# A fused eight-core transformer kernel: the first self-attention projected from centred rows instead of normalized ones

## The chip, the cores and the metric

The kernel runs on the eight cores of one Trainium2 chip. Each core works by itself on two of the sixteen sequences (64 tokens each, 128 features), so 128 tokens by 128 features per core, and nothing passes between cores. The time is the device time of the slowest core in microseconds. A core's span runs from its first to its last instruction.

## The reference, cut to what matters

Four layers follow each other: a transformer layer with rotary self- and cross-attention and a feed-forward part, a cross-attention layer with a feed-forward part, a layer that replaces the top ten tokens, and a layer with self-attention, cross-attention and eight experts. The change touches only the head of the first layer:

```python
h = _ln(x, ln1_g, ln1_b)                 # (x - m) / sqrt(v + EPS) * g + b
q = (h @ sa_wq + sa_bq).reshape(Bx, Lx, H, HD) * scale
k = (h @ sa_wk + sa_bk).reshape(Bx, Lx, H, HD)
v = (h @ sa_wv + sa_bv).reshape(Bx, Lx, H, HD)
q = _apply_rope(q, cos[:Lx], sin[:Lx])   # x1*c - x2*s, x2*c + x1*s
k = _apply_rope(k, cos[:Lx], sin[:Lx])
a = _attn(q, k, v, causal=True).reshape(Bx, Lx, E)
```

## The kernel before, in words

All features lie on partitions and all 128 tokens of a core along the free axis; everything but two bf16 helpers is f32. There is no loop over tiles: one core's activations are one 128x128 tile, and the program is a chain of small steps. Nothing schedules it. The order on each engine is the order of the code in that engine's function (sync, gpsimd, scalar, vector, tensor), and the engines meet only at semaphores, so an instruction behind a waiting one waits too.

The head of the program runs like this. SyncE issues the loads one after the other, beginning with `x_first` (L281), `early_sb` (the slot table, cosines and sines, L282), the first layer's value and output weights (L283) and `late_sb` (causal mask and others, L284); ScalarE issues the query and key weights, `cols_sb` (gains and biases) and `ctx_sb` (L400 to L402), then loads its function table (L405). TensorE starts with 12 matmuls on zeros (`keep_warm`, L803). It multiplies the input by the centring matrix (L997); ScalarE squares the result (L418); TensorE sums the squares into the variance in two matmuls, first the epsilon (L834), then the squares (L839), both inside `variance`; ScalarE takes Ln (L412) and Exp (L414), which gives `root`, the reciprocal standard deviation. VectorE makes the normalized rows `feat` (L599, L601). TensorE projects keys and queries from `feat`, each with the weights and with "turned" weights, whose halves of a head are swapped (L1003, L1005, L842, L844). VectorE adds biases and multiplies by cosine and sine, then adds both parts (`rope_biased`, L604 to L606), for keys and then for queries. Keys are spread over slots by ScalarE (L475) and GpSimd (L348). The causal mask is put into the score banks by a matmul of `ident16` with `causal16` (L1017), both cast by VectorE (L681, L682) after a wait for `late_sb`. Then come the first scores (L873):

```python
dve.wait_ge(cols_loaded, 16)
features("sa0", 1)
dve.wait_ge(ident_made, 1)
dve.wait_ge(late_loaded, 16)
v.tensor_copy(ident16[:, :], ident[:, :])
v.tensor_copy(causal16[:, :], table("causal")).then_inc(mask_made, 1)
dve.wait_ge(early_loaded, 16)
dve.wait_ge(k_projected, 1)
rope_biased("sa0", "k", ps_k[:, P:3 * P], rope_k, rope_k[:, 2]).then_inc(keys_roped, 1)
```

After the scores the attention runs through row maxima (L615), subtraction (L621, and L443 on ScalarE), transposes (L961), exponentials (L451), and the matmuls for denominators and outputs (L970), of which the denominators read `late_sb`. All later layers follow in the same manner.

Of the kernel before, what the change touches and what calls it, by code (L numbers as in the profile page):

```python
# [10 lines left out]
ALU = mybir.AluOpType  # L11
ACT = mybir.ActivationFunctionType
# [5 lines left out]
P = 128  # L18
# [53 lines left out]
SMALL = [("sa0", "bo"), ("ca0", "bq"), ("ca0", "bqr"), ("ca0", "bo"), ("ca1", "bq"), ("ca2", "bo"), ("ff0", "f0"), ("ff0", "f1"), ("ff0", "f2"), ("ff0", "f3"),  # L72
         ("sa3", "bq"), ("sa3", "bk"), ("sa3", "bo"), ("ca3", "bq"), ("ca3", "bo")]

COLS = [("sa0", c) for c in ("g", "b", "bq", "bqr", "bk", "bkr", "bv")]
# [19 lines left out]
for _n, _w in (("causal", SEQ), ("ones", 3 * HALF_F), ("fold", SEQ), ("before", SEQ), ("before8", EXPERTS * EXPERTS)):  # L95
    LATE[_n] = (_at, _w)
    _at += _w
# [3 lines left out]
WARM = {"start": 12, "first square": 2, "first root": 8}  # L101
# [5 lines left out]
def build(nc, x_in, ctx_in, weights, w2t_in, mlp_w, moe_w1, moe_w2, moe_b2, router_w, cols, moe_cols, early, late, out):  # L107
    with ExitStack() as ctx:
# [42 lines left out]
        rope_q, rope_k = (sb(f"rope_{k}", [P, 3, SEQS_CORE, SEQ]) for k in "qk")  # L151
# [56 lines left out]
        k_turned, q_turned, ca0_turned = sem("k_turned"), sem("q_turned"), sem("ca0_turned")  # L208
# [61 lines left out]

        def angles(name):
            return table(name).rearrange("p (o q) -> p o q", o=1).broadcast_to([P, SEQS_CORE, SEQ])
# [32 lines left out]
        def _(pool):  # L305
# [10 lines left out]
            for tile, base, fill, made in ((centre, centre_base, 1.0 - 1.0 / D, centre_made), (ident, ident_base, 1.0, ident_made)):  # L316
                pool.affine_select(out=tile[:, :], in_=base[:, :], compare_op=ALU.not_equal, fill=fill, base=0,
                                   pattern=[[-1, P]], channel_multiplier=1).then_inc(made, 1)
            pool.wait_ge(qk_loaded, 16)
            pool.tensor_copy(as_halves(turned_weight("sa0", "q")), turned(weight("sa0", "q"))).then_inc(q_turned, 1)  # L320
            pool.memset(values[:, :, :, :, :].rearrange("p a b t f -> p (a b t f)"), 0.0).then_inc(zeros_made, 1)
# [23 lines left out]

            pool.wait_ge(early_loaded, 16)
            pool.wait_ge(keys_roped, 1)
            pool.tensor_tensor(keys[:, 0, :, ACT_SLOTS:SLOTS, :], spread(rope_k[:, 2].rearrange("p s q -> p (s q)"), SLOTS - ACT_SLOTS), slots(ACT_SLOTS), ALU.mult).then_inc(keys_pool_spread, 1)  # L348
# [50 lines left out]
        def _(act):  # L399
            act.dma_start(w_sb[:, 0:2, :], weights[:, 0:2, :]).then_inc(qk_loaded, 16)  # L400
            act.dma_start(cols_sb[:, :], cols).then_inc(cols_loaded, 16)
# [18 lines left out]
            def place_values(name, ps):  # L420
                act.wait_ge(v_projected, VALUED.index(name) + 1)
                if name == "sa0":
                    act.wait_ge(zeros_made, 1)
# [37 lines left out]
            act.wait_ge(sums_made, 1)  # L461
            square(1)
            take_root("sa0")
            act.wait_ge(qk_loaded, 16)
            nc.scalar.copy(as_halves(turned_weight("sa0", "k")), turned(weight("sa0", "k"))).then_inc(k_turned, 1)
            act.wait_ge(cols_loaded, 16)
            act.wait_ge(early_loaded, 16)

            act.wait_ge(small0_made, 1)
# [3 lines left out]
            act.wait_ge(keys_roped, 1)  # L473
            for t in range(ACT_SLOTS):
                ins = nc.scalar.activation(keys[:, 0, :, t, :], rope_k[:, 2], ACT.Copy, scale=table("slot")[:, t:t + 1])  # L475
            ins.then_inc(keys_act_spread, 1)
# [86 lines left out]
        def _(dve):  # L563
# [95 lines left out]

            def rank_tokens():  # L660
                dve.wait_ge(tokens_copied, 1)
# [13 lines left out]
            v.memset(eps_col[:, :], LN_EPS).then_inc(sums_made, 1)  # L675

            dve.wait_ge(cols_loaded, 16)
# [582 lines left out]
```

## Time and profile before

| what | us |
|---|---|
| median of 3 runs | 91.60 (90.94 to 91.74) |
| the profiled execution | 90.39 |
| span of its slowest core, core 1 | 88.2 |
| shortest span (core 3) | 87.5 |
| busy on core 1: PE / ScalarE / VectorE / GpSimd | 78.4 / 47.7 / 43.2 / 19.9 |

The profiled execution's time is 2.2 us above the slowest core's span, and 1.21 us below the median of the runs shown. Busy shares are averages over the whole span; here only the first eighth of it is changed.

### The profile page before, as it was taken

How to read it: one execution, taken by the hardware profiler on the slowest of the kernel's cores; microseconds unless marked ns; L12 is line 12 of the kernel's file. 1: busy time of each engine (PE TensorE's matmuls, PEld its weight loads, DVE VectorE, ACT ScalarE, POOL GpSimd, SP SyncE). 2: the span in 40 equal slices, each digit the busy share in tenths (PEclk: the TensorE clock that was granted, in tenths of full speed). 3: DMA queues.
4: the chain of work that ended last, by engine and by line, in shares of the span. 5: the costliest groups of instructions: out<-in, count | busy, mean ns of one | idle time of the engine just before them, and what ended most of it. 6: DMA issues, size and time to landing. Idle time of an engine off the chain costs nothing.

```text
span 88.2 us, 2485 instructions; the slowest of 8 cores (87.5 to 88.2 us)
## 1 busy us (share of the span) xinstructions
PE 78.4 (89%) x1006; PEld 62.0 (70%) x1006; DVE 43.2 (49%) x148; ACT 47.7 (54%) x145; POOL 19.9 (23%) x39
## 2 busy tenths in 40 slices
PE   6997799788999998989879797999899899999980
PEld 4557568565789983758648573777467699998980
DVE  2014697646673336561397549863765255211220
ACT  0540656431736961796757232913361888885750
POOL 3270635870007037007003920002000000000000
PEclk9999999999999999999999999999999999999999
DMA  0889999999997100000000000000000000000001
GB/s 21 142 237 306 310 261 296 286 313 364 312 357 305 59 7 0 0 7 0 0 0 0 7 0 0 0 7 0 0 0 7 0 0 0 0 0 7 0 0 33
DMA packets 2907, 8.04 MB, mean 91 GB/s; under 512 B 712, under 2 KB 1616, under 8 KB 2640
## 3 DMA queue, kind: packets, MB, share of 16 engines
q1 hardware_dynamic: 2464, 7.66, 28.2%
q10 hardware_dynamic: 432, 0.23, 0.9%
q8 instruction: 8, 0.13, 0.6%
q14 instruction: 3, 0.02, 0.1%
HBM read 7.82 MB, written 0.07 MB: 89 GB/s over the span
## 4 chain that ended last, share of the span: by engine, by line
PE 63%; DVE 17%; DMA 7%; ACT 3%; issue 3%; POOL 2%; SPq 1%; DVEq 0%
PE ps_s L1119 8%; PE ps_s L961 8%; DMA late_sb<-in_late 7%; PE ps_s L970 6%; DVE row_max L615 5%; PE ps_k L1129 4%; PE ps_q L1129 4%; PE ps_s L873 3%; PE ps_k L839 2%; PE ps_s L861 2%; PE ps_x L817 2%; PE ps_x L826 2%; DVE shifted L621 2%; DVE rden L645 2%; PE ps_q L842 2%
## 5 line engine op out<-in xcount | busy, mean ns | idle before, releaser
L552 ACT ACTIVATE hid_e<-ps_s,moe_cols_sb 128x128 f32<-128x128 f32 x32 | 11.4, 367 | 3.0 <-PE ps_s L1119 1.0
L1119 PE MATMUL ps_s<-feat,moe_sb 128*128 128x128 f32 x64 | 12.0, 277 | 0.3 <-DVE feat L601 0.3
L961 PE MATMUL ps_s<-ident,shifted 128*128 128x128 f32 x48 | 9.3, 292 | 2.3 <-DVE shifted L621 2.1
L443 ACT ACTIVATE shifted<-ps_s,row_max 128x64 f32<-128x64 f32 x24 | 5.6, 315 | 9.8 <-DVE row_max L615 9.8
L615 DVE TENSOR_REDUCE row_max<-ps_s 128x4 f32<-128x256 f32 x24 | 9.0, 416 | 3.2 <-PE ps_s L873 3.2
L451 ACT ACTIVATE probs_t<-ps_s 128x256 f32<-128x256 f32 x24 | 8.7, 386 | 3.0 <-PE ps_s L961 3.0
L1119 PEld LDWEIGHTS ps_s<-feat,moe_sb 128*128 128x128 f32 x64 | 9.5, 192 | 0.6 <-DVE feat L601 0.6
L405 ACT ACT_TABLE_LOAD x6 | 7.7, 1283 | 2.2 <-issue 2.1
L645 DVE RECIPROCAL rden<-ps_s 128x64 f32<-128x64 f32 x11 | 6.1, 558 | 4.5 <-PE ps_s L970 4.4
L961 PEld LDWEIGHTS ps_s<-ident,shifted 128*128 128x128 f32 x48 | 5.2, 144 | 4.3 <-DVE shifted L621 3.1
L873 PE MATMUL ps_s<-keys,queries 32*64 32x256 f32 x96 | 6.5, 384 | 1.3 <-DVE queries L606 0.5
L803 PE MATMUL ps_s<-zeros 128*32 128x256 bf16 x37 | 6.4, 328 | 0.9 <-POOL zeros L314 0.9
L621 DVE TENSOR_TENSOR shifted<-ps_s,row_max 128x256 f32<-128x256 f32 x18 | 6.9, 413 | 0.0
L418 ACT ACTIVATE squares<-ps_x 128x128 f32<-128x128 f32 x6 | 1.7, 278 | 9.1 <-PE ps_x L826 8.0
L1129 PE MATMUL ps_q<-moe_sb,hid_e 128*128 128x128 f32 x32 | 6.3, 278 | 0.0
L1129 PE MATMUL ps_k<-moe_sb,hid_e 128*128 128x128 f32 x32 | 5.9, 280 | 0.0
L873 PEld LDWEIGHTS ps_s<-keys,queries 32*64 32x64 f32 x96 | 3.4, 131 | 3.4 <-ACT keys L475 0.8
L335 POOL TENSOR_SCALAR stream_next<-stream,cols_sb 128x128 f32<-128x128 f32 x3 | 1.8, 606 | 16.7 <-DVE stream L577 16.7
L803 PEld LDWEIGHTS ps_s<-zeros 128*32 128x32 bf16 x37 | 3.7, 112 | 2.3 <-POOL zeros L314 0.9
L970 PE MATMUL ps_s<-probs_t,late_sb 128*32 128x64 f32 x192 | 5.2, 225 | 0.0
L970 PE MATMUL ps_s<-probs_t,values 128*32 128x64 f32 x192 | 4.9, 219 | 0.0
L1129 PEld LDWEIGHTS ps_q<-moe_sb,hid_e 128*128 128x128 f32 x32 | 4.9, 192 | 0.0
(214 smaller groups left out, 149.9 us busy)
## 6 DMA issues: line engine op xcount, KB each, us to landing
moe_sb<-in_moe_w SPq DMA_DIRECT2D x2, 2048.0 KB
w_sb<-in_weights SPq DMA_DIRECT2D x4, 320.0 KB, 10.0
mlp_sb<-in_mlp_w SPq DMA_DIRECT2D x2, 512.0 KB, 9.1
w2t_sb<-in_w2t SPq DMA_DIRECT2D x1, 256.0 KB, 6.2
w_sb<-in_weights SPq DMA_DIRECT2D x1, 256.0 KB, 8.6
w_sb<-in_weights SPq DMA_DIRECT2D x1, 192.0 KB, 5.1
late_sb<-in_late SPq DMA_DIRECT2D x1, 152.0 KB, 6.0
w_sb<-in_weights ACTq DMA_DIRECT2D x1, 128.0 KB, 3.0
```

Source lines behind the costliest of these rows:

```text
L405: nc.scalar.preload_act_table_set(name)
L451: nc.scalar.activation(probs_t[:, b], both, ACT.Exp, scale=SCALE).then_inc(probs_ready, 1)
L552: nc.scalar.activation(hid_e[:, e % 2, c, :], ps_s[:, c, 0:P], ACT.Gelu, bias=moe_cols_sb[:, i:i + 1]).then_inc(expert_active, 1)
L615: v.tensor_reduce(row_max[:, b], scores[b % STRIPS], AX_X, ALU.max, negate=(b == ACT_BANK)).then_inc(row_max_ready, 1)
L621: v.tensor_tensor(shifted[:, b].rearrange("p (t k) -> p t k", t=SLOTS), scores[b % STRIPS], most, ALU.subtract).then_inc(shift_done, 1)
L645: v.reciprocal(rden[:, s], ps_s[:, s * STRIPS, 0:SEQ]).then_inc(den_inverted, 1)
L803: mm(bank[0:BLOCK_F, WARM_N:2 * WARM_N], zeros16[:, :].broadcast_to([P, BLOCK_F]), zeros16[:, :].broadcast_to([P, WARM_N]), start=True, st ...
L873: ins = mm(ps_s[h * SEQ:(h + 1) * SEQ, s * STRIPS + g, 0:SLOTS * SEQ], queries[r, s], keys[r, a, s].rearrange("p t k -> p (t k)"), start=n ...
L961: ins = nc.tensor.transpose(ps_s[:, b, at:at + HALVES * SEQ], shifted[:, b, j * BLOCK:(j + 1) * BLOCK], ident[:, :])
L970: ins = mm(ps_s[k * BLOCK_F:(k + 1) * BLOCK_F, s * STRIPS + (what is not None), 0:SEQ], cells[:, h * HALF_F:h * HALF_F + BLOCK_F], probs_t ...
L1119: mm(ps_s[:, c, 0:P], moe1_sb[:, e, c * P:(c + 1) * P], feat[:, :], start=True, stop=True).then_inc(expert_hidden, 1)
L1129: ins = mm(ps_e[e % 2][:, 0:D], hid_e[:, e % 2, c, :], moe2_sb[:, e, c, :], start=(c == 0), stop=(c == CH - 1))
```

## The change

1. Keys and queries of the first self-attention are projected from `centred_sb`, the centred rows times the gain (copied by VectorE once the squares are read), instead of from `feat`. `root` is multiplied into the cosines and sines (`rooted_angles`, 128x256), and one multiplication of 128x256 makes both rotary products (`rope_first`).
2. The layer norm's shift and the biases become per-feature constants: four matmuls of one column each (`ps_u[:, 0:4]`), added to the stored biases by VectorE (`small_sb`), then multiplied by cosine and sine on ScalarE, four activations. A reduction over four parts (128x512 to 128x128) on VectorE adds products and bias parts.
3. The epsilon's matmul of the variance (`open_variance`) moves ahead of the wait for the input.
4. Matmuls on zeros: 8 instead of 12 at the start, 4 instead of 8 later, and 2 new ones.
5. `feat` is now made by GpSimd (for the values only). The turned key weights move from ScalarE to GpSimd; GpSimd's zeroing of `values` is cut in two halves around them.
6. Loads: the causal mask moves from `late_sb` to `early_sb` (196 instead of 132 columns); `early_sb` and `cols_sb` change queues; `late_sb` goes behind the next layer's weights, and TensorE waits for it only ahead of the first denominators.
7. On ScalarE the copies of the folded output weights go behind the spreading of the keys; on TensorE the mask, the values and the fold change places.

```diff
-for _n, _w in (("slot", SLOTS), ("cos", SEQ), ("sin", SEQ)):
+for _n, _w in (("slot", SLOTS), ("cos", SEQ), ("sin", SEQ), ("causal", SEQ)):
-WARM = {"start": 12, "first square": 2, "first root": 8}
+WARM = {"start": 8, "first square": 2, "first biases": 2, "first root": 4}
...
             sp.dma_start(x_first[:, :], x_in).then_inc(x_loaded, 16)
-            sp.dma_start(early_sb[:, :], early).then_inc(early_loaded, 16)
+            sp.dma_start(cols_sb[:, :], cols).then_inc(cols_loaded, 16)
             sp.dma_start(w_sb[:, 2:5, :], weights[:, 2:5, :]).then_inc(w_loaded["sa0"], 16)
+            sp.dma_start(w_sb[:, 5:10, :], weights[:, 5:10, :]).then_inc(w_loaded["ca0"], 16)
             sp.dma_start(late_sb[:, :], late).then_inc(late_loaded, 16)
-            sp.dma_start(w_sb[:, 5:10, :], weights[:, 5:10, :]).then_inc(w_loaded["ca0"], 16)
...
+            pool.memset(zeros_first, 0.0).then_inc(zeros_made, 1)
             pool.wait_ge(qk_loaded, 16)
-            pool.tensor_copy(as_halves(turned_weight("sa0", "q")), turned(weight("sa0", "q"))).then_inc(q_turned, 1)
+            for which in "kq":
+                pool.tensor_copy(as_halves(turned_weight("sa0", which)), turned(weight("sa0", which))).then_inc(sa0_turned, 1)
+            pool.memset(zeros_last, 0.0).then_inc(zeros_made, 1)
...
+            pool.wait_ge(first_copied, 1)
+            pool.wait_ge(root_ready, 1)
+            pool.tensor_tensor(feat_a[:, :], centred_sb[:, :], root[:, :], ALU.mult).then_inc(pool_feat_a, 1)
+            pool.wait_ge(pool_feat_a, 1)
+            pool.wait_ge(cols_loaded, 16)
+            pool.tensor_scalar(feat[:, :], feat_a[:, :], col("sa0", "b"), None, ALU.add).then_inc(feat_ready, 1)
...
-            act.dma_start(cols_sb[:, :], cols).then_inc(cols_loaded, 16)
+            act.dma_start(early_sb[:, :], early).then_inc(early_loaded, 16)
...
-            nc.scalar.copy(as_halves(turned_weight("sa0", "k")), turned(weight("sa0", "k"))).then_inc(k_turned, 1)
...
+            act.wait_ge(first_biases, 1)
+            for parts, b in ((rope_k, "bk"), (rope_q, "bq")):
+                nc.scalar.activation(parts[:, 2], angles("cos"), ACT.Copy, scale=small("sa0", b))
+                nc.scalar.activation(parts[:, 3], angles("sin"), ACT.Copy, scale=small("sa0", b + "r")).then_inc(first_biases_roped, 1)
...
+            def rope_first(n, ps, parts, dst):
+
+                v.tensor_tensor(parts[:, 0:2], ps.rearrange("p (t s q) -> p t s q", t=2, s=SEQS_CORE), rooted_angles[:, :, :, :], ALU.mult).then_inc(first_products, 1)
+                dve.wait_ge(first_products, n + 1)
+                dve.wait_ge(first_biases_roped, n + 1)
+                return v.tensor_reduce(dst, parts[:, 0:4].rearrange("p t s q -> p (s q) t"), AX_X, ALU.add)
...
             dve.wait_ge(cols_loaded, 16)
-            features("sa0", 1)
-            dve.wait_ge(ident_made, 1)
-            dve.wait_ge(late_loaded, 16)
-            v.tensor_copy(ident16[:, :], ident[:, :])
+            dve.wait_ge(squared, 1)
+            v.tensor_scalar(centred_sb[:, :], ps_centred, col("sa0", "g"), None, ALU.mult).then_inc(first_copied, 1)
+            dve.wait_ge(early_loaded, 16)
             v.tensor_copy(causal16[:, :], table("causal")).then_inc(mask_made, 1)
-            dve.wait_ge(early_loaded, 16)
+            dve.wait_ge(first_smalls, 2)
+            first = COLS.index(("sa0", "sbk"))
+            v.tensor_tensor(small_sb[:, 0:4], ps_u[:, 0:4], cols_sb[:, first:first + 4], ALU.add).then_inc(first_biases, 1)
+            wait_root("sa0")
...
+            open_variance()
             pe.wait_ge(centre_made, 1)
             pe.wait_ge(x_loaded, 16)
             mm(ps_centred, centre[:, :], x_first[:, :], start=True, stop=True).then_inc(centred_ready, 1)
             keep_warm(WARM["first square"], ps_s[:, 3])
-            variance("sa0")
+            close_variance("sa0")
+            keep_warm(WARM["first biases"], ps_s[:, 3])
+            pe.wait_ge(cols_loaded, 16)
+            pe.wait_ge(qk_loaded, 16)
+            mm(ps_u[:, 0:1], weight("sa0", "k"), col("sa0", "b"), start=True, stop=True)
+            mm(ps_u[:, 2:3], weight("sa0", "q"), col("sa0", "b"), start=True, stop=True).then_inc(first_smalls, 1)
+            pe.wait_ge(sa0_turned, 2)
+            mm(ps_u[:, 1:2], turned_weight("sa0", "k"), col("sa0", "b"), start=True, stop=True)
+            mm(ps_u[:, 3:4], turned_weight("sa0", "q"), col("sa0", "b"), start=True, stop=True).then_inc(first_smalls, 1)
```

On TensorE, from the start of the program to the projections of the first attention, the order before is this (`zeros` is the operand of the matmuls on zeros, `ps_k<-squares` the variance):

```order
L803 MATMUL ps_s<-zeros 32x256 x11
L997 MATMUL ps_x<-x_first,centre 128x128 [waits x_loaded,centre_made,sums_made]
L803 MATMUL ps_s<-zeros 32x256 x2
L834 MATMUL ps_k<-eps_col,mean_of 128x128
L839 MATMUL ps_k<-squares,mean_of 128x128 [waits squared]
L803 MATMUL ps_s<-zeros 32x256 x8
L1003 MATMUL ps_k<-feat,w_sb 128x128 [waits feat_ready,qk_loaded]
L1005 MATMUL ps_k<-feat,turned_sb 128x128 [waits k_turned]
L842 MATMUL ps_q<-feat,w_sb 128x128 [waits q_turned]
```

The same stretch of the changed kernel, with its own line numbers:

```order
L838 MATMUL ps_s<-zeros 32x256 x7
L867 MATMUL ps_k<-eps_col,mean_of 128x128 [waits sums_made]
L1042 MATMUL ps_x<-x_first,centre 128x128 [waits x_loaded,centre_made]
L838 MATMUL ps_s<-zeros 32x256 x2
L875 MATMUL ps_k<-squares,mean_of 128x128 [waits squared]
L838 MATMUL ps_s<-zeros 32x256 x2
L1048 MATMUL ps_u<-cols_sb,w_sb 128x1 [waits qk_loaded,cols_loaded]
L1049 MATMUL ps_u<-cols_sb,w_sb 128x1
L1051 MATMUL ps_u<-cols_sb,turned_sb 128x1 [waits sa0_turned]
L1052 MATMUL ps_u<-cols_sb,turned_sb 128x1
L1054 MATMUL ps_s<-centred_sb,w_sb 128x128 [waits first_copied]
```

The epsilon's matmul now stands ahead of the wait for the input, four one-column matmuls stand between the variance and the projections, and the projections no longer wait for `feat`.

On VectorE, from the first features to the queries, the order before is this:

```order
L599 SCALAR_TENSOR_TENSOR feat_a<-ps_x,cols_sb,root 128x128 [waits root_ready,cols_loaded]
L601 TENSOR_SCALAR feat<-feat_a,cols_sb 128x128 [waits feat_a_ready]
L681 CAST ident<-ident 128x128 [waits late_loaded,ident_made]
L682 CAST causal<-late_sb 128x64
L604 SCALAR_TENSOR_TENSOR rope_k<-ps_k,cols_sb,early_sb 128x128 [waits k_projected,early_loaded]
L605 SCALAR_TENSOR_TENSOR rope_k<-ps_k,cols_sb,early_sb 128x128
L606 TENSOR_TENSOR rope_k<-rope_k 128x128 [waits dve_chain]
```

In the changed kernel the same stretch reads:

```order
L708 TENSOR_SCALAR centred_sb<-ps_x,cols_sb 128x128 [waits squared,cols_loaded]
L710 CAST causal<-early_sb 128x64 [waits early_loaded]
L713 TENSOR_TENSOR small_sb<-ps_u,cols_sb 128x4 [waits first_smalls]
L716 TENSOR_TENSOR rooted_angles<-early_sb,root 128x256 [waits root_ready]
L681 TENSOR_TENSOR rope_k<-ps_s,rooted_angles 128x256 [waits k_projected,angles_rooted]
L684 TENSOR_REDUCE rope_k<-rope_k 128x128 [waits first_biases_roped,first_products]
L681 TENSOR_TENSOR rope_q<-ps_q,rooted_angles 128x256 [waits q_projected]
L684 TENSOR_REDUCE queries<-rope_q 128x128 [waits first_biases_roped,first_products]
```

The wait for `late_sb` is gone from this row of instructions; the wait for the one-column matmuls (`first_smalls`) stands ahead of the wait for `root`.

## Rows read from the trace of the kernel before

**Rows 1.** Spans and granted clock by core.

```profile
core 1: 88.2 us, clock 1.000
core 7: 88.1 us, clock 1.000
```

**Rows 2.** The chain that ended last, core 1: start, length (us), what.

```profile
0.73 0.37 SPq L281
...
2.09 6.02 DMA late_sb<-in_late
...
9.93 0.37 DVE queries L606
10.43 0.66 PE ps_s L873 x8
...
14.96 0.41 PE ps_s L970 x16
```

**Rows 3.** Timeline of core 1: start, length (us), engine, line, instruction, idle before.

```profile
0.88 2.74 PE L803 MATMUL ps_s<-zeros 128*32 128x256 bf16 x12 [0.88 <-POOL zeros L314]
...
3.66 0.77 PE L997 MATMUL ps_x<-x_first,centre 128*128 128x128 f32 x2
...
4.53 0.28 ACT L418 ACTIVATE squares<-ps_x 128x128 f32<-128x128 f32 x1 [1.13 <-PE ps_x L997]
...
4.90 0.49 PE L834 MATMUL ps_k<-eps_col,mean_of 128*128 128x128 f32 x2
...
5.22 0.39 PE L839 MATMUL ps_k<-squares,mean_of 128*128 128x128 f32 x2
...
5.54 1.06 PE L803 MATMUL ps_s<-zeros 128*32 128x256 bf16 x8
5.64 0.28 ACT L412 ACTIVATE logs<-ps_k 128x128 f32<-128x128 f32 x1 [0.84 <-PE ps_k L839]
...
5.95 0.31 ACT L414 ACTIVATE root<-logs 128x128 f32<-128x128 f32 x1
...
8.38 0.28 PE L892 MATMUL ps_x<-cols_sb,w_sb 128*128 128x1 f32 x2
...
8.49 0.30 PEld L1012 LDWEIGHTS ps_u<-ctx_sb,centre 128*128 128x128 f32 x2
...
8.78 0.26 ACT L470 ACTIVATE small_sb<-ps_x,cols_sb 128x1 f32<-128x1 f32 x1 [2.33 <-PE ps_x L892]
...
9.41 0.69 ACT L475 ACTIVATE keys<-rope_k,early_sb 128x128 f32<-128x128 f32 x2 [0.21 <-DVE rope_k L606]
```

**Rows 4.** DMA issues of core 1, the input: KB each, us from issue to landing.

```profile
x_first<-in_x SPq DMA_DIRECT2D x1, 64.0 KB, 2.8
```

**Rows 5.** Groups by shape, core 1: busy us, mean ns of one, idle before.

```profile
L615 DVE TENSOR_REDUCE row_max<-ps_s 128x4 f32<-128x256 f32 x24 | 9.0, 416 | 3.2 <-PE ps_s L873 3.2
L621 DVE TENSOR_TENSOR shifted<-ps_s,row_max 128x256 f32<-128x256 f32 x18 | 6.9, 413 | 0.0
...
L712 DVE COPY w2c_sb<-ps_q 128x512 f32<-128x512 f32 x1 | 0.7, 681 | 0.0
...
L632 DVE TENSOR_TENSOR small_sb<-ps_x,cols_sb 128x3 f32<-128x3 f32 x2 | 0.3, 150 | 0.0
```

**Rows 6.** Timeline of TensorE on core 7, and its landing of the input.

```profile
4.28 0.61 PE L803 MATMUL ps_s<-zeros 128*32 128x256 bf16 x2
4.82 0.80 PE L834 MATMUL ps_k<-eps_col,mean_of 128*128 128x128 f32 x2
5.41 0.63 PE L839 MATMUL ps_k<-squares,mean_of 128*128 128x128 f32 x2
5.97 1.50 PE L803 MATMUL ps_s<-zeros 128*32 128x256 bf16 x8
...
10.41 0.45 PE L873 MATMUL ps_s<-keys,queries 32*64 32x256 f32 x4
...
DMA to landing us min/median/max: 2.2/2.2/2.2
```

More of the change, by code:

```diff
@@ L94 @@
 _at = 0
-for _n, _w in (("causal", SEQ), ("ones", 3 * HALF_F), ("fold", SEQ), ("before", SEQ), ("before8", EXPERTS * EXPERTS)):
+for _n, _w in (("ones", 3 * HALF_F), ("fold", SEQ), ("before", SEQ), ("before8", EXPERTS * EXPERTS)):
     LATE[_n] = (_at, _w)
@@ L149, in build @@
         feat_a, feat = sb("feat_a", [P, P]), sb("feat", [P, P])
-        rope_q, rope_k = (sb(f"rope_{k}", [P, 3, SEQS_CORE, SEQ]) for k in "qk")
+        rope_q, rope_k = (sb(f"rope_{k}", [P, 5, SEQS_CORE, SEQ]) for k in "qk")
+        rooted_angles = sb("rooted_angles", [P, 2, SEQS_CORE, SEQ])
         queries_a = sb("queries_a", [P, SEQS_CORE, SEQ])
@@ L269, in slots, with both @@
             return table("slot")[:, first:SLOTS].rearrange("p (o b q) -> p o b q", o=1, q=1).broadcast_to([P, SEQS_CORE, SLOTS - first, SEQ])
+        def both(ap):
+            return ap.rearrange("p (o q) -> p o q", o=1).broadcast_to([P, SEQS_CORE, SEQ])
         def angles(name):
@@ L460, in _ @@
             load_set("natural_log_exp_and_others")
-            act.wait_ge(sums_made, 1)
             square(1)
             take_root("sa0")
-            act.wait_ge(qk_loaded, 16)
-            nc.scalar.copy(as_halves(turned_weight("sa0", "k")), turned(weight("sa0", "k"))).then_inc(k_turned, 1)
             act.wait_ge(cols_loaded, 16)
             act.wait_ge(early_loaded, 16)
+            act.wait_ge(first_biases, 1)
+            for parts, b in ((rope_k, "bk"), (rope_q, "bq")):
+                nc.scalar.activation(parts[:, 2], angles("cos"), ACT.Copy, scale=small("sa0", b))
+                nc.scalar.activation(parts[:, 3], angles("sin"), ACT.Copy, scale=small("sa0", b + "r")).then_inc(first_biases_roped, 1)
+            act.wait_ge(keys_roped, 1)
+            for t in range(ACT_SLOTS):
+                ins = nc.scalar.activation(keys[:, 0, :, t, :], rope_k[:, 4], ACT.Copy, scale=table("slot")[:, t:t + 1])
+            ins.then_inc(keys_act_spread, 1)
             act.wait_ge(small0_made, 1)
@@ L471, in _ @@
             nc.scalar.copy(woc_sb[:, 0, :], fold_b).then_inc(woc_act_copied, 1)
[L473 to L476, printed above, removed]
             place_values("sa0", ps_u[:, P:2 * P])
@@ L828, in join_heads, with open_variance, close_variance @@
                     mm(ps_stream, weight(name, "o"), heads, start=True, stop=True).then_inc(stream_ready, 1)
[L830 to L833 removed]
+            def open_variance():
                 mm(ps_variance, mean_of[:, :], eps_col[:, :].broadcast_to([P, P]), start=True, stop=False)
+            def close_variance(name):
                 if name == "ca1":
@@ L839, in variance @@
                 mm(ps_variance, mean_of[:, :], squares[:, :], start=False, stop=True).then_inc(variance_ready, 1)
+            def variance(name):
+                if name == "ff0":
+                    pe.wait_ge(biases_ready, 1)
+                open_variance()
+                close_variance(name)
             def project_queries(w, src, w_turned=None):
@@ L1017, in _ @@
                 mm(ps_s[:, b, 0:SLOTS * SEQ], ident16[:, :], later, start=True, stop=False)
+            pe.wait_ge(w_loaded["sa0"], 16)
+            pe.wait_ge(feat_ready, 1)
+            project_values("sa0", feat, ps_u[:, P:2 * P])
+            fold_output("sa0", fold_b)
+            fold_bias("sa0", "bo", 0).then_inc(small0_made, 1)
             pe.wait_ge(keys_act_spread, 1)
```

63 lines of the change are left out of this document (34 added, 29 removed).

## The prediction, written before the result was known

> **What bounds the kernel now.** I read the spans of the cores first, then the chain of waits on the slowest core, then the timeline of the head of the program, and at last the same stretch on another core.
>
> The cores are nearly alike: core 1 takes 88.2 us and core 7 88.1 us [rows 1]. The reader is to see in the chain that it begins with a load: `late_sb` takes 6.02 us from 2.09 us on, so lands at 8.11. VectorE's casts and both rotary steps hang on it, the queries end at 10.30, and the first scores start at 10.43 [rows 2]. From the scores' start to the end of the span it is 88.2 - 10.43 = 77.8 us on core 1 and 88.1 - 10.41 = 77.7 us on core 7 [rows 1, 2, 6]. So everything behind the first scores is one chain of fixed length, and each hundred nanoseconds by which the scores of the slowest core move, moves the end by as much. The change works ahead of this point only; what it does behind it has slack, as shown below. I therefore forecast the start of the first scores and add the rest unchanged.
>
> Ahead of it the chain is: input landed, centring matmul 3.66, squares 4.53 to 4.81, variance in two matmuls 4.90 and 5.22, Ln 5.64, Exp 5.95 to 6.26 [rows 3].
>
> One more thing has to be seen there: TensorE begins at half rate. The granted clock prints 1.000 for every core [rows 1], but on core 1 the first 12 matmuls on zeros take 2.74 us, 0.23 each, and the 8 later ones 1.06 us, 0.13 each [rows 3]: the lower level (1.2 GHz) first, the upper (2.4 GHz) later. Core 7 is still low in its variance (0.59 from one matmul to the next, against 0.32 on core 1), and its 8 zeros take 1.50 us, in between: its clock rises within them, near 6.9 us [rows 3, 6].
>
> **The change part by part.** All on the profiled execution (90.39 us, 2.2 above its span), core 1 first.
>
> *Start.* The centring matmul waits for the input, issued at 0.73 and landed 2.8 later, at about 3.5 [rows 2, 4]. Four zeros fewer therefore bring nothing on core 1; it stays at 3.66. The epsilon's matmul fits into the gap: 8 zeros end at 0.88 + 8 x 0.23 = 2.7, and one f32 matmul at half rate takes 0.59 [rows 3, 6].
>
> *Variance.* The squares end at 4.81 and the closing matmul starts at 4.90, where the epsilon's stood. Ln came 0.42 after the start of the last variance matmul (5.22 to 5.64), so now at 5.32, and `root` ends at 5.94 instead of 6.26: 0.32 gained [rows 3].
>
> *The biases on TensorE.* This is the new late arrival. After the closing matmul come 2 zeros and 4 one-column matmuls. From 5.22 (the next slot, as before), 2 zeros take 0.26 and 0.1 for the change of type, so the first one-column matmul stands at 5.58. One such matmul takes as long as its weights: 0.11 from 8.38 to the next load at 8.49 for its second half, 0.22 in all [rows 3]. The fourth starts at 5.58 + 3 x 0.22 = 6.24; the reader of such a result started 0.40 after (8.38 to 8.78) [rows 3]. VectorE therefore adds the biases at 6.64, and only then looks at `root`, which has been there for 0.7 us. Ln and Exp are hidden behind the biases, not the other way round. A one-column matmul at half rate isn't in the trace: between 0.22 (no slower) and 0.59 (a full f32 matmul of core 7); I take 0.44, twice the fast one.
>
> *VectorE.* Small addition 0.15, angles of 128x256 0.41, a link of 0.04, products of keys 0.41 (the projections, two more slots of 0.22 behind 6.46, are there by then), link 0.04, reduction, the same two for the queries, 0.14 to the scores as now (10.30 to 10.43 [rows 2]). The 0.41 is the subtraction of 128x256, 413 ns [rows 5]. The reduction over 512 elements in steps isn't in the trace. The nearest row is the copy of 128x512, 681 ns; a reduction of 256 takes 416 ns [rows 5], so 0.42 is a lower end and twice that, 0.83, an upper one. I take 0.68. Sum: 0.15 + 0.41 + 0.04 + 0.41 + 0.04 + 0.68 + 0.41 + 0.04 + 0.68 + 0.14 = 3.00. Scores start at 6.64 + 3.00 = 9.64, against 10.43: 0.79 earlier (0.5 to 1.3 by the reduction's ends).
>
> *ScalarE.* Two bias parts as two scaled copies, 0.69 [rows 3], from 6.84 to 7.53; the first reduction starts at 7.69. The queries' parts end at 8.2, wanted at 8.8. This cover is thin, 0.16: if the copies were 0.2 slower, the scores would be as much later, no more. The spreading of the keys (0.69 after 8.37) ends at 9.1, ahead of the queries at 9.5; the folded weights behind it are read only after the first scores.
>
> *GpSimd.* It now makes `feat`; only the values read it, and the score matmuls come later. Its two swaps follow the weights' landing by far less than the 2 us until they are read. I cost both at nothing; if the cover went, TensorE would stall ahead of the scores one for one.
>
> *Loads.* `late_sb` is wanted at the denominators, 4.5 us behind the scores (14.96 [rows 2]); it lay there at 8.11, and the 320 KB let ahead of it would have to take over 5 us to matter. The mask now comes with `early_sb`, second on ScalarE's queue, and is read at about 5.3; `cols_sb`, second on SyncE's, at 4.9. The input, first on its queue, lands at 3.5 [rows 2, 4], so they have 1.8 and 1.4 us more; what either is later than that, the scores are later too.
>
> *Core 7.* Its input lands 2.2 after issue, at 2.9 [rows 6]; with 8 zeros and the epsilon done at 3.3, it centres at about 3.3 instead of 3.55, so the closing matmul starts at 4.82 - 0.25 = 4.57. Then at half rate 0.56 to the zeros, 0.54 for two of them (4.28 to 4.82), first one-column matmul at 5.67, the others at 6.11, 6.55 and, the clock then rising, 6.95; + 0.40 + 3.00 = 10.35, against 10.41 [rows 6]. Here the change gives 0.06, because the work it puts between variance and rotary step stands on TensorE in the stretch at half rate.
>
> **Sum.** The slowest core sets the time. If no core's clock rises later than core 1's, the gain is 0.79; if one rises as late as core 7's, it is 10.43 - 10.35 = 0.08. Which cores are late differs, as far as one execution shows; I take the middle, 0.4, off the median: 91.6 - 0.4 = 91.2 (90.0 for an execution like the profiled one).
>
> **The rivals.**
>
> *More: the loads were worse in the timed runs.* The runs shown span 0.8 us and lie above the profiled one. Before hangs on a load that lands at 8.11, and a later landing is passed on in full; the changed kernel waits for loads that come much earlier. If the runs lost a further 0.4 there, the gain is 0.79 + 0.4: 90.4. For it: the chain of waits. Against: on core 7 the scores are as late as on core 1 without a load in their way.
>
> *Nothing: the biases replace the wait.* Some core in nearly each execution is as late as core 7. Then the one-column matmuls stand where `late_sb` stood: 0.0 to 0.1 gained, 91.5.
>
> *Slower: fewer zeros, later clock.* The start has 8 zeros instead of 12 and a gap while the input is awaited; 4 of 8 are gone behind the variance; one-column matmuls keep the array nearly empty. If a core's clock then rises only after about 8.5 us, the fourth one-column matmul starts at 6.99, the projections of the keys run at 0.44 to 0.59 each and are there near 8.8 instead of 8.0, and from there it is 2.4 to the scores: 11.2, 0.75 after before's, 92.3. It decides from the point where the clock of the latest core rises behind some 7.3 us. For it: core 7 is near that already. Against: TensorE still has something to do for most of the stretch. The Trainium skill speaks against the change here: "TensorE: Matmul & The Clock Gate", Part 1, says that the throttled state is the default and that activity releases it. By that rule, taking activity away can only hold the rise or delay it. The trace agrees that the kernel begins low and rises under the zeros.
>
> **How the numbers follow.** The forecast's case (gain 0.1 to 0.85) has 0.57, more 0.18, nothing 0.15, slower 0.10. One per cent, 0.9 us, is about what a measurement of this kernel tells from no change. Faster by over that: most of the second case and the edge of the first, 0.22. Slower by over that: if the half rate holds still further into the masks and values, 0.06. Within: 0.72. The range goes from the second case, 90.3, to just short of the slower case, 92.1.
>
> **What would show it.** In the changed profile: the closing variance matmul directly after the squares, with Ln some 0.3 earlier; VectorE idle ahead of the bias addition with TensorE named, while `root` is done; the reduction near 0.68; scores on a core with an early clock near 9.6, on a late one above 10.2; the same 77.7 us behind them; no wait for `late_sb`. Wrong would be: the scores waiting for ScalarE's parts or GpSimd's `feat`, a reduction above 0.9, the rest after the scores changed by more than 0.2, or half rate beyond 7.5 us.

## The result, and the profile after

The changed kernel takes 95.16 us (median of 4 executions, 93.83 to 97.51), the kernel before 91.27 (4 executions, 90.45 to 91.74). The ratio is 1.045, with an interval of 1.0391 to 1.0509: slower by 4 to 5 per cent, where no measurable change was forecast. The profiled execution took 95.21. Ratios with an interval leave out the executions over 1.5 per cent above the kernel's fastest and the disturbed ones, in which all cores of one die show a granted clock of 0.85 to 0.93; where a kernel's executions fall into two groups, median and range are given instead.

The first view is the list of spans and granted clocks by core, the one of [rows 1].

```profile
core 0: 88.3 us, clock 1.000
core 1: 91.0 us, clock 1.000
core 2: 88.3 us, clock 1.000
core 3: 91.6 us, clock 0.995
core 4: 90.5 us, clock 1.000
core 5: 93.2 us, clock 1.000
core 6: 88.2 us, clock 1.000
core 7: 91.8 us, clock 0.997
```

Three cores are where all were before; five are 2 to 5 us longer, and which cores are late, and how many (four to six), differs from one execution to the next. So two things are to be explained: why five cores are late, and why three gained nothing.

The late ones first. This is the timeline of TensorE on core 5 with VectorE's last reduction (start, length, engine, line, instruction, count), to be laid beside [rows 3, 6].

```profile
3.39 0.77 PE L1042 MATMUL ps_x<-x_first,centre 128*128 128x128 f32 x2
...
4.62 0.80 PE L875 MATMUL ps_k<-squares,mean_of 128*128 128x128 f32 x2
...
5.89 0.59 PE L1048 MATMUL ps_u<-cols_sb,w_sb 128*128 128x1 f32 x2
...
6.34 0.56 PE L1049 MATMUL ps_u<-cols_sb,w_sb 128*128 128x1 f32 x2
...
7.19 0.57 PE L1052 MATMUL ps_u<-cols_sb,turned_sb 128*128 128x1 f32 x2
...
9.04 0.63 PE L886 MATMUL ps_q<-centred_sb,turned_sb 128*128 128x128 f32 x2
...
9.60 1.04 PE L838 MATMUL ps_s<-zeros 128*32 128x256 bf16 x4
...
10.77 1.05 DVE L684 TENSOR_REDUCE queries<-rope_q 128x128 f32<-128x512 f32 x1
...
11.16 1.06 PE L1065 MATMUL ps_s<-causal,ident 128*128 128x256 bf16 x4
...
12.78 0.80 PE L925 MATMUL ps_x<-centre,w_sb 128*128 128x128 f32 x2
...
13.72 1.98 PE L915 MATMUL ps_s<-keys,queries 32*64 32x256 f32 x16
...
16.97 0.37 PE L934 MATMUL ps_x<-cols_sb,turned_sb 128*128 128x1 f32 x2
...
19.40 0.43 PE L1014 MATMUL ps_s<-probs_t,late_sb 128*32 128x64 f32 x16
```

Read the lengths, not the printed clock: four zeros take 1.04 here, as long as eight at the upper level (1.06 in [rows 3]), and the scores take 1.98. TensorE is at its lower level (1.2 GHz) until nearly 17 us, though there is hardly a gap in its row from 0.88 on. On core 5 the queries are ready at 11.82 (the last reduction starts at 10.77 and takes 1.05), but the scores start at 13.72: TensorE is still busy with its own zeros, context, mask, values and fold at half rate, work that had slack before. Against [rows 2], the scores are 13.72 - 10.43 = 3.29 later. From the scores to the first denominators it is 19.40 - 13.72 = 5.68 here and 14.89 - 10.43 = 4.46 on core 1 before, 1.22 more, again half rate. The row of core 1 before:

```profile
14.89 0.43 PE L970 MATMUL ps_s<-probs_t,late_sb 128*32 128x64 f32 x16
```

With about 0.4 at the end, below, that is 4.9 of the 5.0 us between the two slowest cores.

The same lengths, read on all eight cores, tell when the clock rises: before 5.0 us on the three early cores (0, 2 and 6), that is ahead of the one-column matmuls, and between 10.3 (core 4) and 17 us (core 5) on the five late ones. On none does it rise in between. On the cores of the kernel before it rises between 4.5 and 6.9 us.

Now a core whose clock rises early. Core 2, VectorE with the TensorE and ScalarE rows that it waits for (the last bracket is idle time and what ended it):

```profile
4.30 0.49 PE L875 MATMUL ps_k<-squares,mean_of 128*128 128x128 f32 x2
...
4.82 0.28 ACT L430 ACTIVATE logs<-ps_k 128x128 f32<-128x128 f32 x1 [0.58 <-PE ps_k L875]
...
5.04 0.38 PE L1048 MATMUL ps_u<-cols_sb,w_sb 128*128 128x1 f32 x2
5.13 0.31 ACT L432 ACTIVATE root<-logs 128x128 f32<-128x128 f32 x1
...
5.73 0.36 PE L1052 MATMUL ps_u<-cols_sb,turned_sb 128*128 128x1 f32 x2
...
6.13 0.16 DVE L713 TENSOR_TENSOR small_sb<-ps_u,cols_sb 128x4 f32<-128x4 f32 x1 [0.93 <-PE ps_u L1052]
...
6.41 0.40 ACT L486 ACTIVATE rope_k<-early_sb,small_sb 128x128 f32<-128x128 f32 x1 [0.97 <-DVE small_sb L713]
...
6.75 0.42 DVE L681 TENSOR_TENSOR rope_k<-ps_s,rooted_angles 128x256 f32<-128x256 f32 x1
...
7.21 1.03 DVE L684 TENSOR_REDUCE rope_k<-rope_k 128x128 f32<-128x512 f32 x1
...
8.16 0.41 DVE L681 TENSOR_TENSOR rope_q<-ps_q,rooted_angles 128x256 f32<-128x256 f32 x1
...
8.61 1.04 DVE L684 TENSOR_REDUCE queries<-rope_q 128x128 f32<-128x512 f32 x1
...
9.80 1.09 PE L915 MATMUL ps_s<-keys,queries 32*64 32x256 f32 x16 [0.39 <-DVE queries L684]
```

The chain is the one forecast: `root` is done at 5.44, VectorE waits for the biases until 6.13, ScalarE's parts stay hidden. But from the bias addition to the scores it is 3.67 instead of 3.00, and two reductions of 1.03 account for it. The scores start at 9.80 (10.05 and 9.89 on cores 0 and 6), 0.4 to 0.6 ahead of core 1's 10.43 [rows 2], and yet the span is 88.3. The gain is carried to the last store: it is issued at 85.67 here and at 86.20 on core 1 before. From there to the end it is 2.6 against 2.0. The DMA view of the last microseconds of core 2 (40 slices from 85.4 to 92):

```profile
GB/s 0 0 0 0 0 50 37 255 81 12 9 3 0 0 0 0 0 0 0 0 0 0 0 0 0 0 0 50 0 0 0 0 0 0 0 0 0 0 0 0
...
q14 instruction: 2, 0.02, 1.0%
issues: line engine op xcount, KB each, median us to landing
out<-mix SPq DMA_DIRECT2D x1, 64.0 KB, 2.3
```

A packet of the instruction queue (the 50 in the sixth slice) falls between the store's issue and its data. So it does on all eight cores of the changed kernel, 0.66 to 0.70 behind the issue, with the first data at 0.8; on the cores of the kernel before it starts 1.13 to 1.52 behind the issue, when most of the data have started (the last by 1.22).

### The profile page after: what moved, and what is told of

Read it like the earlier page. It is cut to its first block, busy times and chain, and to the rows that moved or that the text cites. A ratio compares the mean times of both kernels' runs of the same rounds, so it can differ in the third digit from the quotient of the medians.

```text
span 93.2 us, 2500 instructions; the slowest of 8 cores (88.2 to 93.2 us)
## 1 busy us (share of the span) xinstructions
PE 84.3 (90%) x1008; PEld 66.2 (71%) x1008; DVE 45.9 (49%) x147; ACT 49.0 (53%) x148; POOL 21.1 (23%) x43
## 4 chain that ended last, share of the span: by engine, by line
PE 76%; DVE 13%; ACT 3%; issue 3%; POOL 2%; DVEq 0%; POOLq 0%
PE ps_s L1172 8%; PE ps_s L1003 8%; PE ps_s L1014 5%; PE ps_s L838 4%; PE ps_k L1182 4%; DVE row_max L634 4%; PE ps_q L1182 4%; PE ps_s L915 4%; PE ps_k L875 3%; PE ps_k L867 2%; PE ps_s L903 2%; PE ps_x L852 2%; PE ps_q L884 2%; PE ps_x L861 2%; DVE rden L664 2%
## 5 line engine op out<-in xcount | busy, mean ns | idle before, releaser
L915 PE MATMUL ps_s<-keys,queries 32*64 32x256 f32 x96 | 7.4, 427 | 0.8 <-ACT queries L549 0.4
L596 DVE TENSOR_TENSOR stream<-ps_u,stream_next 128x128 f32<-128x128 f32 x8 | 2.3, 289 | 5.2 <-PE ps_u L1126 2.3
## 6 DMA issues: line engine op xcount, KB each, us to landing
w_sb<-in_weights SPq DMA_DIRECT2D x4, 320.0 KB, 10.1
```

Source lines behind the costliest of these rows:

```text
L915: ins = mm(ps_s[h * SEQ:(h + 1) * SEQ, s * STRIPS + g, 0:SLOTS * SEQ], queries[r, s], keys[r, a, s].rearrange("p t k -> p (t k)"), start=n ...
```

## The experiments

Three theories. A: fewer zeros hold TensorE at the lower level. B: the nearly empty one-column matmuls do. C: the added work (the reduction above all) costs what is lost. Every kernel computes the whole reference. The table counts, over the timed executions, the late cores, whose span is above 89.9 us (in the kernel before, 0 of 584 in 73 undisturbed executions beside these), and those above 92. The late cores of the table stand on both dies, most of them at a granted clock of 0.99 to 1.0 (the lowest 0.96).

```
                                     us, median (range)       late cores, of them > 92
changed kernel                       95.16 (93.83-97.51)      20 of 32,  5
e1  changed, zeros as before         95.03 (91.84-95.14)       6 of 32,  6
e2  changed, wide bias matmuls       92.88 (92.43-93.29)      16 of 32,  0
e5  e1 and e2 together               93.47 (93.22-93.58)       5 of 32,  0
e6  e5, additions for the reduction  92.85 (91.20-92.89)       5 of 32,  0
e8  e6, epsilon behind the centring  92.50 (91.49-92.54)       7 of 32,  0
e9  e8, zeros ahead of the biases    92.92 (91.53-93.10)       5 of 32,  0
e3  before, 8 and 4 zeros            95.15 (92.57-95.62)      21 of 32, 13
e10 before, 8 zeros at the start     91.46 (91.08-92.00)       0 of 80,  0
e11 before, 4 zeros behind variance  95.47 (90.35-95.57)       7 of 32,  4
e14 the same again                   92.69 (90.40-95.64)       8 of 80,  6
e13 e11 and 2 f32 matmuls            90.54 (90.39-91.70)       0 of 80,  0
```

**e1 and e3: the zeros alone, both ways.** e1 puts the zeros of before into the changed kernel, e3 those of the changed kernel into the one before:

```diff
-WARM = {"start": 8, "first square": 2, "first biases": 2, "first root": 4}
+WARM = {"start": 12, "first square": 2, "first biases": 2, "first root": 8}
```
```diff
-WARM = {"start": 12, "first square": 2, "first root": 8}
+WARM = {"start": 8, "first square": 2, "first root": 4}
```

Expected of e1: 

> The changed kernel with before's matmuls on zeros (12 at the start, 8 behind the projections, the 2 new ones kept). Theory A, the zeros taken away leave TensorE at half rate beyond 10 us on most cores: the spans come back below 89 us on all cores, 91.0 to 91.8 us. Theory B, the four one-column matmuls are what holds it there: several spans stay above 90 us, 93.5 to 95.5 us. Theory C, the added work itself costs the time, whatever the rate: 95 us as it is.

Expected of e3: 

> The kernel before with only the zeros of the change (8 at the start, 4 behind the variance). Theory A: the half rate lasts on some cores, above 92.5 us and spans above 89.5 us. Theory B and theory C: within 0.4 us of the kernel before, since only idle time on TensorE grows.

e3 alone costs what the whole change costs: 95.15. So A is enough in the kernel before. In the changed kernel e1 brings most cores back (88.7 to 89.4 in its profile) but leaves six at 92.7 to 93.1, in three of four executions, so that the median stays where it was: A is not all. The zeros have a price too: with twelve of them ahead of the epsilon's matmul, the centring starts at 4.14 on the cores of e1's profile, against 3.28 on the early cores of the changed kernel. e1 puts back the zeros at the start and those behind the projections at once; which of them count in the changed kernel was not tried.

**e2 and e5: bias matmuls of 128 columns.**

```diff
-            mm(ps_u[:, 0:1], weight("sa0", "k"), col("sa0", "b"), start=True, stop=True)
+            mm(ps_u[:, 0:P], weight("sa0", "k"), col("sa0", "b").broadcast_to([P, P]), start=True, stop=True)
...
```

Expected of e2: 

> The changed kernel with the four one-column matmuls made 128 columns wide (same weights, the shift repeated along the columns; VectorE reads one column of each), at the same issue time by their weight loads. Theory A (zeros): still above 93.5 us, spans above 90 us. Theory B (one-column matmuls): the rate rises by about 8 us on every core, 91.0 to 92.2 us. Theory C: 95 us as it is.

Expected of e5: 

> The changed kernel with both: before's 12 and 8 zeros, and the four one-column matmuls 128 columns wide. Theory A+B (either one alone keeps some cores at half rate; together they are the whole loss of the clock): no core above 90 us, 91.2 to 91.8 us in every run, so still 0.7 to 1.2 slower than before for the work of the new chain. If something else of the change holds the rate down as well: runs of 93 us and more remain.

e2: ratio to before 1.0199 (1.0119 to 1.0279); e5: 1.0308 (1.023 to 1.0386), so the runs of 93 us remain and A and B together are not the whole loss. With wide matmuls no core reaches 92, with or without the zeros; the late ones of e5 stand at 91.2 to 91.5, those of e1 at 92.7 to 93.1. B holds as a second part: one column instead of 128 makes a late core later. The traces agree: on three cores of e2 (4, 5 and 7) the clock rises near 7 us, within the wide matmuls, where it rises on no core of the changed kernel or of e1. The zeros govern how many cores are late (from 20 to 6 of 32 with narrow matmuls, from 16 to 5 with wide ones), the width how late they are.

**e10 and e11: which zeros.** One of the two numbers each, in the kernel before ("start": 8, or "first root": 4).

Expected of e10: 

> The kernel before with 8 instead of 12 zeros at the start alone. If the gap while the input is awaited is what holds the rate down in e3_fewer: 92.5 to 95.5 us. If the four zeros behind the variance are: within 0.4 us of before.

Expected of e11: 

> The kernel before with 4 instead of 8 zeros behind the variance alone. If these hold the rate down in e3_fewer: 92.5 to 95.5 us. If the four at the start do: within 0.4 us of before. If only both together do, both this and e10_start8 are within 0.4 us of before.

e10: ratio 1.0037 (1.0 to 1.0073), no late core. e11: its best execution is as fast as before, 90.35, and the others have a core at 93. Alone, the four zeros taken away behind the variance make late cores and the four at the start make none. But the start is not without effect. In e10's profile the clock rises between 7.2 and 10.1 us on all eight cores (before: 4.5 to 6.9), with spans of 88.2 to 89.3, and with both sets gone 21 of 32 cores are late (e3), against 15 of 112 in e11 and its repetition e14. TensorE on a late core of e11:

```profile
6.17 1.04 PE L803 MATMUL ps_s<-zeros 128*32 128x256 bf16 x4
7.83 0.76 PE L1003 MATMUL ps_k<-feat,w_sb 128*128 128x128 f32 x2 [0.62 <-DVE feat L601]
8.38 0.64 PE L1005 MATMUL ps_k<-feat,turned_sb 128*128 128x128 f32 x2
...
12.67 1.98 PE L873 MATMUL ps_s<-keys,queries 32*64 32x256 f32 x16
14.59 0.80 PE L879 MATMUL ps_x<-gained_sb,centre 128*128 128x128 f32 x2
```

On this core the clock did not rise within the four zeros. A gap of 0.62 follows, where before's zeros ran until `feat` was there, and then a row of matmuls, f32 for the most part, at half rate until about 19.6 us.

**e13, e14, e15: what the four zeros did.** e14 is e11 again. e13 adds two f32 matmuls behind its four zeros; e15 makes the four 512 columns wide.

```diff
             keep_warm(WARM["first root"], ps_s[:, 3])
+            for _ in range(2):
+                mm(ps_s[:, 3, WARM_N:WARM_N + P], mean_of[:, :], eps_col[:, :].broadcast_to([P, P]), start=True, stop=True)
```

Expected of e13: 

> The kernel before with four zeros behind the variance in place of eight, and then two f32 matmuls of 128 columns (four instructions, 0.22 us apart at the upper clock), so that TensorE is at work for about as long as with eight zeros. If time at work is what counts: no core at 93 us, 91.3 us as before. If f32 matmuls don't do what zeros do: executions of about 95 us with one to three cores at 93, as with four zeros alone.

Expected of e14: 

> The control: four zeros behind the variance and nothing in place of the other four. Most executions about 95 us with one or two cores near 93, as in the first run of it; if all executions are near 90.5 to 91.5, that run was chance and the four zeros explain nothing.

Expected of e15: 

> The kernel before with four zero matmuls of 512 columns behind the variance in place of eight of 256. If columns (time at work on bfloat16) count: 91.3 us as before, no late core. If the number of instructions counts: about 95 us, as with four.

e13: ratio 1.0011 (0.9964 to 1.0057), no late core in 80, against 8 of 80 for e14 on the same chip, there in six of ten executions. e15: 90.98 to 91.03, ratio 1.0051 (1.0031 to 1.0071), no late core in its three undisturbed executions, which are few: four of e14's ten have none either. So in the kernel before the fill need not be bfloat16 (e13), and fewer and longer matmuls seem to do as well (e15): what the two share with the kernel before is that TensorE is at work for most of the time until `feat` comes. Whether the work counts or the closed gap was not told apart, and e13's effect stands on these counts, as no core of its profile rises behind the first four. On core 1 the clock rises within them and the rest only closes the gap:

```profile
5.97 0.95 PE L803 MATMUL ps_s<-zeros 128*32 128x256 bf16 x4
6.85 0.71 PE L1002 MATMUL ps_s<-eps_col,mean_of 128*128 128x128 f32 x4
7.62 0.46 PE L1005 MATMUL ps_k<-feat,w_sb 128*128 128x128 f32 x2
```

**e6 and e16: the reduction and the last store.** e6 is e5 with two additions in the reduction's place; e16 is e5 with two small fills on VectorE early on.

```diff
-                return v.tensor_reduce(dst, parts[:, 0:4].rearrange("p t s q -> p (s q) t"), AX_X, ALU.add)
+                link(v.tensor_tensor(parts[:, 0:2], parts[:, 0:2], parts[:, 2:4], ALU.add))
+                return v.tensor_tensor(dst, parts[:, 0], parts[:, 1], ALU.add)
```
```diff
             v.tensor_copy(ident16[:, :], ident[:, :])
+            link(v.memset(own_junk[:, :], 0.0))
+            link(v.memset(rank_junk[:, :], 0.0))
```

Expected of e6: 

> The same as e5_both, and the reduction over four parts (1.03 us each in the changed kernel's trace, twice on the way to the scores) written as two additions (0.42 and 0.29 us and a link). If the strided reduction is what makes the new chain longer than forecast: 0.5 to 0.6 us below e5_both, 90.6 to 91.2 us. If the scores wait for something else by then (ScalarE's parts, the spreading of the keys): less than 0.2 below it.

Expected of e16: 

> The changed kernel with the zeros and wide bias matmuls (as in the run of both) and the reduction kept, and two small fills more on VectorE in the first microseconds, so that its program has two instructions and two waits more, as with the two additions. If the length of VectorE's program moves the last store, its issue to the end takes 1.9 to 2.0 us as with the additions; if the reduction itself does it, 2.4 to 2.5 us as before the fills.

VectorE on core 7 of e6:

```profile
7.90 0.43 DVE L684 TENSOR_TENSOR rope_k<-rope_k 128x256 f32<-128x256 f32 x1
8.36 0.29 DVE L685 TENSOR_TENSOR rope_k<-rope_k 128x128 f32<-128x128 f32 x1
...
9.02 0.67 DVE L684 TENSOR_TENSOR rope_q<-rope_q 128x256 f32<-128x256 f32 x1
9.73 0.34 DVE L685 TENSOR_TENSOR queries<-rope_q 128x128 f32<-128x128 f32 x1
```

It is 0.75 for the keys (7.90 to 8.65) instead of 1.03, and 1.05 for the queries (9.02 to 10.07), where GpSimd spreads the keys at the same time: 0.3 gained in all, half of what was expected. The early cores in the profile of e6 are 88.0 to 88.6, against 88.9 to 89.5 of e5, and the larger part of that is the last store: from its issue to the end it is 2.3 to 2.7 us on all cores of the changed kernel, e1, e2 and e5, and 1.9 to 2.0 in e6. In e16, which keeps the reduction, it is 1.91 to 2.0 on all cores. So the reduction is not the cause: what e6 and e16 have in common is a VectorE program that is longer by two instructions. In both the instruction packet starts 0.2 to 0.5 ahead of the store's issue. On all 32 cores of the four slow-store profiles it starts 0.65 to 0.70 behind it, just ahead of the data, and on those of the kernel before, where the store takes 1.9 to 2.0, at 1.13 or later. That it delays the store when it falls just ahead of the data fits all of them, but was not tried by itself.

**e8, e9, e17: late cores with as many zeros as before.** e8 moves epsilon's matmul behind the centring in place of two zeros; e9 puts eight zeros ahead of the bias matmuls and two behind the projections; e17 makes the eight fourteen.

```diff
-WARM = {"start": 12, "first square": 2, "first biases": 8, "first root": 2}
+WARM = {"start": 12, "first square": 2, "first biases": 14, "first root": 2}
```

Expected of e8: 

> e6_adds with the epsilon's matmul behind the centring matmul, in place of the two zeros there, so that it delays neither. Centring at 3.55 again instead of about 4.0, and scores 0.3 to 0.4 earlier than in e6_adds if the rate is up by then: 90.2 to 90.9 us. If the rate comes later for it (theory A): runs above 92 us.

Expected of e9: 

> e8_centre_first with the eight zeros ahead of the bias matmuls instead of behind the projections (8 and 2 instead of 2 and 8), so that the first 7 us have as many zeros as in the kernel before. Theory D, the zeros (bf16, back to back) raise the clock and the f32 matmuls with a weight load each do less for it, wide or not: no core rises after 8 us, no span above 89.8, 91.0 to 91.8 us in every run, with the biases 0.6 to 1.3 later. If f32 matmuls do as much: late cores with spans above 90 remain as in e8_centre_first, 92.5 us or more by the later biases.

Expected of e17: 

> The changed kernel with two additions, wide bias matmuls and epsilon's matmul behind the centring, and fourteen zeros in place of eight between the variance and the bias matmuls. Six zeros more take 0.65 us at the upper clock, all of it on the way to the scores on early cores, so spans of 89.0 to 89.8. If an unbroken stretch of zeros ahead of the f32 matmuls is what raises the clock: no core at 90.7 or above, about 91.8 us. If late cores are as frequent as with eight (5 of 32): 93.3 us median.

e8: ratio 1.0171 (1.0088 to 1.0253); e9: 1.0119 (1.0035 to 1.0204), which leaves out two of its four executions, 93.1 and 93.09; e17: 93.45 us, 1.0277 (1.0199 to 1.0356), with 8 of 32 cores above 90.5 where its early ones are at 89.0 to 90.2. TensorE on a late core of e17:

```profile
5.58 3.17 PE L839 MATMUL ps_s<-zeros 128*32 128x256 bf16 x14
8.68 0.79 PE L1048 MATMUL ps_u<-cols_sb,w_sb 128*128 128x128 f32 x2
9.27 0.42 PE L1049 MATMUL ps_u<-cols_sb,w_sb 128*128 128x128 f32 x2
```

All fourteen zeros run at the lower level, and the clock rises at about 9.3, behind them. A longer stretch of zeros ahead of the f32 matmuls does not cure the late cores: that theory (D in the expectation of e9) falls. With the zeros back, the matmuls wide, the additions in and the epsilon moved, e8 still takes 92.50 against 90.47 for before on its chip; these 2 us are the late cores that remain, which no run explains.

**e4, e7, e12: the load part alone, and a faster kernel?** e4 is the kernel before with the mask in the early tables, so that only the denominators wait for `late_sb`. e7 also drops the two zeros between centring and variance; e12 is e7 again on another chip.

```diff
-            dve.wait_ge(late_loaded, 16)
...
+                if name == "sa0":
+                    pe.wait_ge(late_loaded, 16)
...
-            keep_warm(WARM["first square"], ps_s[:, 3])
```

Expected of e4: 

> The kernel before with the causal mask in the early tables, so that the rotary steps no longer wait for the late tables (TensorE waits for them ahead of the first denominators). If that load set the time of the slowest core, 0.3 to 0.8 us faster; if other cores are as late without it, as core 7 was, 0.0 to 0.3 us faster. Theories A, B and C say nothing on it.

Expected of e7: 

> e4_mask_early (the kernel before with the mask in the early tables) without the two zeros between the centring matmul and the variance, so that the epsilon's matmul no longer stands behind them. If the clock is as before: the variance is there 0.2 to 0.4 earlier and the scores too, 0.2 to 0.4 us below e4_mask_early. Theory A: even two zeros fewer leave some cores at half rate longer, runs above 91.8 us become more frequent.

Expected of e12: 

> e7_no_zeros_square once more, with more rounds: the load and the epsilon's matmul freed, nothing added. 0.3 to 1.0 per cent faster than the kernel before, 89.8 to 90.4 us; if the first result was luck of the clock, the interval includes 1.

e4: 90.95, ratio 0.9999 (0.9944 to 1.0054). In its profile three cores start the scores at 9.55 to 9.61 and one at 10.34: behind the wait for the load stood the clock of the latest core. Its early cores are ahead of the changed kernel's (9.80 to 10.05): beside the load, the rest of the change gained an early core nothing. e7: 89.98 (89.93 to 91.52, 10 executions), ratio 0.9927 (0.988 to 0.9975). e12: ratio 0.9932 (0.9884 to 0.998), but here 8 of 12 executions have a core at 88.8 to 89.4, which the ratio partly leaves out; the median of all is 91.35, against 91.23 for before. By the ratio it is 0.7 per cent faster than the kernel before; over all executions of that chip it is not.

## Why the prediction was wrong

**The step that failed** is the weight and the price of the clock. The sum for a late core let the clock rise near 6.95 us, as on core 7 before, though of the eight zeros within which it had risen there only two stand in that place now; in the changed profile it rises on no core between 5.0 and 10.3 us. The rival "fewer zeros, later clock" had a chance of 0.10 and a price of 0.75 us; it was what happened, at five times the price. Two pieces of its reckoning failed. "TensorE still has something to do for most of the stretch" was the argument against it: core 5 shows a row nearly without gaps that stays at 1.2 GHz to 17 us, so a busy row is no pledge of the upper level. And the price assumed that VectorE stays the last to arrive. Its first part held: the projections of the keys are there at 8.93 on core 5, for 8.8 in the price. But the queries then come at 11.82, the scores wait 1.9 us longer for TensorE's own queue at half rate, and behind the scores half rate costs 1.22 more.

The cause is shown in part. Fewer zeros make late cores in the kernel before (e3, e11, e14) and more zeros make fewer of them in the changed one (e1); one-column matmuls make late cores later (e2, e5). In the kernel before, filling the time of the four zeros takes the late cores away (e13). In the changed kernel the four stand behind the projections instead of ahead of them, so that this result does not carry over by itself. Which core is late is open, and so is why one in six or so stays late in the changed kernel with the zeros put back: neither the place nor the length of the zeros cured it (e8, e9, e17). A run without the bias matmuls on TensorE, the largest piece of new work there, was not made.

"TensorE: Matmul & The Clock Gate" of the Trainium skill, Part 1, has the throttled state as the default, released by activity. The trace agrees in direction, 20 of 32 cores late with fewer zeros, but not in core 5, which is at work nearly without a gap and yet stays at the lower level to 17 us; there the measurement decides. In the forecast the direction was weighed too lightly.

**The reduction** was mis-sized: 1.03, above the upper bound of 0.83; two of them cost 0.70 more than the sum has. The bound took twice the contiguous reduction of 256 for one of 512 in steps. On core 2 this hardly shows, by luck: the scores are only 0.16 behind the sum's 9.64, as its input landed 2.3 after the issue (2.8 on the sum's core) and its clock rose before 4.3 us, so that the biases were added at 6.13 instead of 6.64. "VectorE: DVE Perf Modes" of the Trainium skill, in its rules for kernel authors, calls `tensor_reduce` the slowest of the engine's operations and says to consider restructuring; two additions in place of each were 0.3 us faster here, both taken together.

**The rest behind the scores** was to stay at 77.7 us. On the early cores it did up to the last store; that took 0.4 to 0.6 longer. With the reduction this took the early cores' whole gain: 88.3, 88.3 and 88.2, where the sum had 0.79 less than 88.2. C, with the store, is therefore true of the early cores, while the late ones set the time.

**What held.** The closing matmul stands directly behind the squares, and Ln 0.52 behind it (0.42 forecast). `root` is ahead of the biases by 0.7 us. A one-column matmul at half rate starts 0.43 after the last (0.44). ScalarE's parts, GpSimd's `feat` and the moved loads cost nothing, and nothing waits for `late_sb`. That its going alone brings nothing (e4, 0.9999) is what the sum for a late core said (0.06 us).

## What to carry to other kernels

Work that only fills TensorE's waits is part of the critical path when the clock has not risen yet: before removing it, find the core that is latest to rise and ask what fills its gap then. Compare cores and many executions: a rare late core sets the time of all eight, and one execution can miss it (e11 has both 90.35 and 95.5). A part that makes no late core alone can still make many together with another (e10, e11 and e3). For a short sum of strided parts, try additions in place of a reduction.

## What was not expected of the hardware

- The granted clock prints 1.000 for cores whose TensorE runs at half rate for 9 to 16 us. The lengths of matmuls of one shape are the reliable sign.
- VectorE's cast of 128x128 to bfloat16 took 1.04 us instead of 0.23, on all cores of the changed kernel, while GpSimd's fill ran. The timeline of core 2:

```profile
1.85 1.06 POOL L327 MEMSET values<- 128x1152 f32 x1
...
1.95 1.04 DVE L704 CAST ident<-ident 128x128 bf16<-128x128 f32 x1 [0.67 <-POOL ident L323]
```

The cast ends just behind the fill. "SBUF — State Buffer" of the Trainium skill, under "Who interferes with whom", says that VectorE in its two-port modes, which a cast can enter, contends with GpSimd, and that whoever issues first holds the shared ports for the whole instruction; the rows agree, with the fill 0.10 ahead. The cast is off the path here, as the squares come later.
- Two small instructions at the start of VectorE's program made the last store, over 80 us later, 0.5 us shorter (e16 against e5). "Runtime: NRT & Kernel Launch" of the Trainium skill, under "Instruction fetch mechanics", says that code is fetched in blocks while the kernel runs, mostly hidden. The instruction packets near the store agree; the 0.5 us, if they are the fetch's, were not hidden.
